# A graph-attention layer over an 8192 x 8192 adjacency matrix: the opening stage, the order of column halves and the distance between transposes and products changed together

### What is the reference?

```python
def reference(x, adj, W, a):             # x: 8192 x 64 f32, adj: 8192 x 8192 int32, W: 64 x 64, a: 128 x 1
    h = maximum(layernorm(x), 0)
    Wh = h @ W
    e = (Wh @ a[:64])[:, None] + (Wh @ a[64:])[None, :]
    e = leaky_relu(e, 0.2)
    scores = where(adj > 0, e, -9e15)
    h_prime = softmax(scores, axis=1) @ Wh
    return x + elu(h_prime)
```

### Which lines change?

It changes these things at once:

- In the preface GpSimd adds the minus means to x, ScalarE forms them, two dummy activations call for the tables of Sqrt and Exp early, and one of the products over TensorE gives minus s, so that `step` takes its bias from Wh. The scaled vector u is formed together with V: Wh has a column of ones.
- V is built in four rounds; rounds 0 and 1 before the first body, rounds 2 and 3 by calls between the steps of the first body's units. The first products wait for the round that they read.
- A body still has 8 units, but they are the first column halves of four blocks and then their second halves, where before it was two blocks with both halves and then two more.
- The product of unit k stands behind the transposes of unit k + 1 instead of k + 2; `codes`, `edges` and the last steps of a body move with it.
- The output of the last body is stored by SyncE instead of GpSimd.

The core of the diff:

```diff
-        adj_v = adj.rearrange("(w p b) j -> w b p j", p=P, b=2)
+        adj_v = adj.rearrange("(i k p b) j -> k b i p j", p=P, b=2, k=KE // 2)
         x_i = x.rearrange("(i w p b) f -> i p w b f", p=P, b=2, w=2)
         out_i = out.rearrange("(i w p b) f -> i p w b f", p=P, b=2, w=2)
 
         def block_and_half(k):
 
-            return k % 2, k % PU // 2
+            return k % KE, k // KE
...
-                def load(w, t):
-                    b, h = block_and_half(t // UT)
-                    col = h * UW + t % UT * TW
-                    sp.dma_start(adj_ring[:, t, :], adj_v[w, b, :, col:col + TW] if isinstance(w, int) else
-                                 adj_v[bass.ds(w, 1), b, :, col:col + TW].rearrange("o p j -> p (o j)"))\
+                def load(i, k, c):
+                    b, h = block_and_half(k)
+                    t = b * UT + c
+                    col = h * UW + c * TW
+                    rows = adj_v[b // 2, b % 2]
+                    sp.dma_start(adj_ring[:, t, :], rows[i, :, col:col + TW] if isinstance(i, int) else
+                                 rows[bass.ds(i, 1), :, col:col + TW].rearrange("o p j -> p (o j)"))\
                         .then_inc(s_adj[t], 16)
 
-                for t in range(RT):
-                    load(0, t)
-                with sp.Fori(1, NW) as w:
-                    for t in range(RT):
-                        sp.wait_ge(s_edge, w * RT + t - RT + 1)
-                        load(w, t)
+                def load_when_free(i, k, c):
+                    sp.wait_ge(s_edge, (i * BU + k) * UT + c - RT + 1)
+                    load(i, k, c)
+                for k in range(BU):
+                    for c in range(UT):
+                        if k < KE:
+                            load(0, k, c)
+                        else:
+                            load_when_free(0, k, c)
+                with sp.Fori(1, NI) as i:
+                    for k in range(BU):
+                        for c in range(UT):
+                            load_when_free(i, k, c)
+                sp.wait_ge(s_res, NI)
+                sp.dma_start(out_i[NI - 1], res[:, :, :].rearrange("p (w b) f -> p w b f", b=2)).then_inc(s_last, 16)
+                sp.wait_ge(s_last, 16)
...
+                for b in range(NR):
+                    if b:
+                        pool.wait_ge(s_xc, b)
+                    pool.wait_ge(s_nm, b + 1)
+                    nc.gpsimd.tensor_tensor(xh[:, out_of(b)], xh[:, out_of(b)],
+                                            stat[:, 1, out_of(b)].unsqueeze(2).to_broadcast([P, RR, F]), ALU.add)\
+                        .then_inc(s_xc, 1)
...
+                pool.wait_ge(s_lo, 2 * NR)
+                x_of(0)
+                for i in range(NI - 1):
                     pool.wait_ge(s_res, i + 1)
                     pool.dma_start(out_i[i], res[:, :, :].rearrange("p (w b) f -> p w b f", b=2)).then_inc(s_out, 16)
 
-                for i in range(NI):
-                    body(i)
-                pool.wait_ge(s_out, 16 * NI)
+                    pool.wait_ge(s_pos, i + 1)
+                    pool.wait_ge(s_out, 16 * (i + 1))
+                    x_of(i + 1)
...
+                nc.scalar.activation(unused[:, 0:1], ones[:, 0:1], ACT.Sqrt).then_inc(s_table, 1)
+                def minus_means(b):
+                    act.wait_ge(s_sum, b + 1)
+                    nc.scalar.activation(stat[:, 1, out_of(b)], stat[:, 0, out_of(b)], ACT.Copy, scale=-1.0 / F)\
+                        .then_inc(s_nm, 1)
...
-                                         bias=ns[:, B:B + 1] if isinstance(B, int) else ns[:, bass.ds(B, 1)],
+                                         bias=(Wh[:, B, 0:1] if isinstance(B, int) else
+                                               Wh[:, bass.ds(B, 1), 0:1].rearrange("p o f -> p (o f)")),
...
+                deviation(3)
+                act.wait_ge(s_norm, 2)
+                nc.scalar.activation(ext[0:F, 2:3], norm2[:, :], ACT.Sqrt, scale=float(F)).then_inc(s_sq2, 1)
+                nc.scalar.activation(unused[:, 1:2], ones[:, 0:1], ACT.Exp).then_inc(s_table, 1)
+                spread(1)
+                act.wait_ge(s_lim, 1)
+                t_all = Wh[:, :, 1]
+                nc.scalar.activation(uu[:, 0], t_all, ACT.Exp, bias=lim[:, 0:1]).then_inc(s_u, 1)
+                nc.scalar.activation(uu[:, 1], t_all, ACT.Exp, bias=lim[:, 1:2], scale=ALPHA).then_inc(s_u, 1)
+                spread(2)
                 spread(3)
-                high_parts(0)
-                act.wait_ge(s_ns, 1)
                 act.wait_ge(s_trow, 4)
                 step(0, 0)
+                high_parts(0)
                 spread(4)
                 spread(5)
+                step(0, 1)
+                copy_unit(0, 0)
                 high_parts(1)
-                step(0, 1)
                 spread(6)
                 spread(7)
-                high_parts(2)
-                high_parts(3)
-                act.wait_ge(s_yy, 2)
-                nc.scalar.activation(ab[:, :], yy[:, :], ACT.Exp).then_inc(s_ab, 1)
-                nc.scalar.activation(umin[:, :], lim[:, 1:2], ACT.Exp, bias=lim[:, 3:4], scale=-1.0)\
+                act.wait_ge(s_code, TWO + 1)
+                step(0, 2)
+                act.wait_ge(s_yy, 1)
+                nc.scalar.activation(ab[:, :], yy[:, :], ACT.Exp, scale=1 - ALPHA).then_inc(s_ab, 1)
+                nc.scalar.activation(umin[:, :], lim[:, 2:3], ACT.Exp, bias=lim[:, 0:1], scale=-1.0)\
                     .then_inc(s_umin, 1)
-                copy_unit(0, 0)
                 act.wait_ge(s_trow, JB // TR)
-                step(0, 2)
 
                 def body(i, first=False, last=False):
                     for k in range(BU):
...
                             copy_unit(i, k + 1)
-                        if k == 1 and not first:
+                        if k == 0 and not first:
                             copy_lows(i - 1, 1)
-                        if k == 5:
+                        if k == 6:
                             copy_lows(i, 0)
+                        if first and k == 1:
+                            high_parts(2)
+                        if first and k == 2:
+                            high_parts(3)
                         if not (last and k + 3 >= BU):
                             step(i, k + 3)
-                        if k == 4 and not first:
+                        if k == 2 and not first:
                             negative_part(i - 1)
...
+                edges(0, 0)
+                dve.wait_ge(s_lim, 3)
...
                 products(0)
-                edges(0, 0)
+                edges(0, 1)
                 low_parts(0)
+                codes(0, 0)
...
                 products(1)
-                edges(0, 1)
+                edges(0, 2)
                 low_parts(1)
...
+                    lead = 3 if first else 2
                     for k in range(BU):
-                        if not (last and k + 2 >= BU):
-                            codes(i, k + 2)
+                        if not (last and k + 1 >= BU):
+                            codes(i, k + 1)
                         find_ups(i, k)
-                        if not (last and k + 3 >= BU):
-                            edges(i, k + 3)
-                        if k == 2 and not first:
+                        if k == 1 and not first:
                             take_sums(i - 1, 1)
                             divide(i - 1)
-                        if k == 5 and not first:
+                        if k == 4 and not first:
                             result(i - 1)
-                        if k == 6:
+                        if k == 7:
                             take_sums(i, 0)
-                dve.wait_ge(s_lo, 2 * NR)
-                dve.wait_ge(s_ab, 1)
+                        if k + lead < (BU if last else BU + 2):
+                            edges(i, k + lead)
+                        if first and k == 0:
+                            products(2)
+                        if first and k == 1:
+                            low_parts(2)
+                            products(3)
+                        if first and k == 2:
+                            low_parts(3)
...
+                def multiply_unit(i, k, first=False):
                     b, h = block_and_half(k)
-                    o = k // PU
-                    sums_of = acc[o][b]
-                    if k % PU == 0:
+                    o = b // 2
+                    sums_of = acc[o][b % 2]
+                    if h == 0 and b % 2 == 0:
                         pe.wait_ge(s_acc[o], ONE + i)
                     pe.wait_ge(s_up, i * BU + k + 1)
-                    pe.sem_inc(s_go, 1)
                     up8, down8 = [m.bitcast(F8).rearrange("p (g q b) -> p g b q", q=P, b=2)
                                   for m in (ups[:, k % 2], codeT[:, k % RC])]
                     for j in range(HB):
                         jb = h * HB + j
```

(109 more changed lines are left out.)

268 lines of the change are left out of this document (107 added, 161 removed).

### What did one profiled run look like?

One profiled execution on the slowest core, in us unless ns is written; L12 is line 12 of the kernel. 1 busy time (PEld: TensorE's weight loads), 2 busy tenths in 40 slices (PEclk: granted clock), 3 DMA queues, 4 the chain that ended last, 5 costly groups with the idle time before them and its releaser, 6 DMA issues.

```text
span 720.2 us, 24610 instructions
## 1 busy us (share of the span) xinstructions
PE 638.5 (89%) x10422; PEld 627.6 (87%) x10422; DVE 625.0 (87%) x640; ACT 633.3 (88%) x361; POOL 36.1 (5%) x47
## 2 busy tenths in 40 slices
PE   5753999999899998999899898989899998999891
PEld 4533999999899898989899898989899898989891
DVE  7897899999898989989898989889898989889851
ACT  5587999999899897989899897989899897989840
POOL 1000000101000010101000010000000000000000
PEclk9985999999999999999999999999999999999996
DMA  9663999999999999999999999999999999999900
GB/s 319 274 244 129 400 423 420 421 419 423 418 422 420 422 418 422 420 422 423 420 421 419 422 419 421 420 422 420 420 422 420 422 418 422 419 422 421 411 26 9
DMA packets 42882, 275.02 MB, mean 382 GB/s; under 512 B 4976, under 2 KB 9072, under 8 KB 10096
## 3 DMA queue, kind: packets, MB, share of 16 engines
q1 hardware_dynamic: 41024, 270.55, 91.1%
q0 software_dynamic: 1536, 4.20, 1.6%
q10 hardware_dynamic: 304, 0.03, 0.0%
HBM read 272.66 MB, written 2.10 MB: 382 GB/s over the span
## 4 chain that ended last, share of the span: by engine, by line
DMA 50%; DVE 19%; ACT 11%; PE 9%; issue 7%; SPq 1%; DVEq 1%; ACTq 0%; POOL 0%
DMA adj_ring<-in_adj 50%; DVE code L432 10%; ACT work L331 8%; PE psum L684 3%; PE psum L682 3%; PE psum L667 2%; DVE code L439 2%; SPq L219 1%; DVE work L445 1%; ACT work L338 1%; ACT trow L305 1%; DVE V L531 1%; DVE lows L402 1%; DVE lows L411 1%; DVE Wh L421 1%
## 5 line engine op out<-in xcount | busy, mean ns | idle before, releaser
L684 PE MATMUL psum<-V,work 128*128 128x130 f16 x4096 | 498.8, 222 | 0.0
L682 PE MATMUL psum<-V,work 128*128 128x130 f16 x4096 | 498.6, 221 | 0.0
L331 ACT ACTIVATE work<-trow,ns 128x4096 int8<-128x4096 f32 x128 | 477.1, 3727 | 0.0
L682 PEld LDWEIGHTS psum<-V,work 128*128 128x128 fp8e4 x4096 | 405.0, 99 | 0.0
L684 PEld LDWEIGHTS psum<-V,work 128*128 128x128 fp8e4 x4096 | 400.9, 98 | 0.0
L432 DVE TENSOR_SCALAR code<-adj_ring 128x4096 uint8<-128x4096 int32 x128 | 294.1, 2298 | 41.9 <-DMA adj_ring<-in_adj 40.3
L667 PE MATMUL psum<-identb,code 128*128 128x128 bf16 x2048 | 139.9, 223 | 52.8 <-DVE code L439 45.4
L667 PEld LDWEIGHTS psum<-identb,code 128*128 128x128 bf16 x2048 | 122.9, 100 | 58.0 <-DVE code L439 45.4
L439 DVE SCALAR_TENSOR_TENSOR code<-work,code 128x1024 int32<-128x1024 int32 x128 | 156.8, 1225 | 15.0 <-ACT work L331 12.6
L338 ACT COPY work<-psum 128x1024 int32<-128x1024 int32 x128 | 130.2, 1017 | 39.2 <-PE psum L667 38.4
L445 DVE TENSOR_SCALAR work<-work 128x1024 int32<-128x1024 int32 x128 | 87.9, 686 | 3.2 <-PE psum L684 3.2
(11 more groups left out here) (77 smaller groups left out, 133.5 us busy)
## 6 DMA issues: line engine op xcount, KB each, us to landing
adj_ring<-in_adj SPq DMA_DIRECT2D x256, 1024.0 KB, 15.4
work<-in_x SPq DMA_DIRECT2D x4, 512.0 KB, 6.1
xg<-in_x POOLq DMA_DIRECT2D x16, 128.0 KB, 6.0
out_y<-res POOLq DMA_DIRECT2D x16, 128.0 KB, 5.9
W<-in_L_gnn_W ACTq DMA_DIRECT2D x2, 16.0 KB, 4.4
a_sb<-in_L_gnn_a ACTq DMA_DIRECT2D x1, 0.5 KB, 5.9
```

The source lines that it names most:

```text
L331: nc.scalar.activation(sign[:, k % 2].bitcast(I8), trow[:, h * UW:(h + 1) * UW], ACT.Sign, bias=ns[:, B:B + 1] if isinstance(B, int) else ...
L682: nc.tensor.matmul(sums_of[:, 0:FP], up8[:, j // 2, j % 2], V[:, jb, 0:FP], start=h == 0 and j == 0, stop=False, skip_group_check=True)
L684: last = nc.tensor.matmul(sums_of[:, FP:2 * FP], down8[:, j // 2, j % 2], V[:, jb, FP:2 * FP], start=False, stop=h == 1 and j == HB - 1, s ...
```

### What were the times without the change?

| what | value |
|---|---|
| time, median of 3 runs (range) | 724.67 us (723.67 to 726.57) |
| the profiled execution: its time, its span | 723.94 us, 720.2 us |
| TensorE busy (matmuls) | 638.5 us (89%) |
| ScalarE busy | 633.3 us (88%) |
| VectorE busy | 625.0 us (87%) |
| GpSimd busy | 36.1 us (5%) |
| DMA | 275.02 MB, mean 382 GB/s over the span |
| adjacency loads | 256 of 1 MB, median 15.4 us from issue to landing |

### What was expected?

The prediction took DMA, at 421 GB/s, to bound the steady part and summed 724.7 - 12 (start) - 5 (end) - 1 (store) to about 706 us, with 697 to 716 us in 8 of 10 cases.

### Did it help?

Run time went down by 2.6%.

| | before | after |
|---|---|---|
| time, median (range) | 725.03 us (723.67 to 726.57, 4 runs) | 706.38 us (705.83 to 707.3, 4 runs) |
| ratio, with its 95% interval | | 0.9743 (0.9721 to 0.9766) |
| the profiled execution: time, span | 723.94, 720.2 us | 705.83, 704.0 us |

The change makes the kernel 18.65 us faster by the medians, and 18.1 us by the two profiled executions, which the traces can take apart. (The 724.67 us given above for the kernel before are the median of the first three of these four runs.)

The account below looks back on a forecast made before the run.

Parts of the forecast that it names:

- The bound: Steady part: bound by DMA at 421 GB/s, 5.06 us a unit; the change moves no byte of this.
- The slack of the other engines: Steady part: engines other than DMA are 94% busy or less and so leave slack.
- The rival: All 128 units: transposes, copy, ups, product no longer hide; 5.2 instead of 5.06 us each, about 737 us; slower given 0.07.
- The start: Start of the kernel: DMA time lost while the ring has no work, 60 to 70 us, is won back; 12 us.
- The readings of the tiles: First units: edges of unit 3 at about 45 us instead of 67.16, of unit 7 near 76 instead of 85.54.
- the load of unit 11: Start: it lands some 12 us earlier than before, at about 83 instead of 94.5 us.
- the stream is unbroken from about there: Start: the adjacency stream runs without a break from about 76 us, where edges of unit 7 should start.
- the early table, the centring off VectorE and the postponed V: Start: Exp's table called early, centring off VectorE and half of V postponed bring edges of unit 3 to about 45 us.
- The end: Behind the last transposes: two products of about 3.75 us instead of three, and last edges less delayed; 5 us.
- The store: Last store: a hardware store in place of the GpSimd one issued at 709.88 us gives about 1 us.

### Why was the prediction right in its sum, and where its steps were off?

The main cause of the gain is that the adjacency stream runs without the gap at the start. Before, the memory moved 2 GB/s between 60 and 70 us, because the load of unit 7 waits for VectorE to have read unit 3, at 67.16 us. After, that reading starts at 48.30 us and the memory moves 243 GB/s in the same stretch. The steady part is bound by DMA at 420 to 421 GB/s in both, so what the stream gains at the start it keeps: 8.1 of the 18.1 us between the two profiled executions. Another 4.6 us are won between the last reading of a tile and the last product, 3.3 us behind the last result because SyncE makes the last store, and 0.2 us in a jump behind it. The remaining 1.9 us lie outside the span of the instructions, and their cause stays open.

The prediction was 706 us and the measured median 706.38 us; its terms taken as written, 724.7 - 12 - 5 - 1, make 706.7 us. Its steps fared as follows.

1. **The bound.** That the steady part is bound by DMA, and that the change moves none of its bytes, was right: 420 to 421 GB/s with a full share from 200 to 600 us in every kernel run here. The slack of the other engines was read too large: the prediction had them 94% busy or less, but its row gives 94.12 us of 97, which is 97%, for TensorE, and 93.70 us, also 97%, for ScalarE. The rival was that a unit gets dearer with one unit less between transposes and products, for a kernel of 737 us. It didn't come about: in the kernel before with this alone the rate stayed 420 to 421 GB/s.

2. **The start: 12 us predicted, 8.1 us measured.** The readings of the tiles were forecast well: unit 3 at about 45 us (48.3), unit 7 at about 76 us (75.56). But the 12 us were more than these give. The prediction had the load of unit 11 land at 83 instead of 94.5 us; 94.5 us is when unit 10 had landed before, and unit 11 landed at 99.5 us before and at 88.6 us after, 10.9 us earlier. At 95 us the stream was 10.7 us ahead. Wrong, too, was "the stream is unbroken from about there". VectorE's `edges` runs three units ahead in the first body and two in the others, so beside unit 7 of the first body there is no `edges`, and 9.5 us lie between those of units 9 and 10 (83.50 and 93.04 us). The ring runs out of free tiles, the memory moves 306, 391 and 243 GB/s from 95 to 104 us, and 2.6 us of the lead are gone. In the changed kernel with `edges` three ahead in all bodies the memory moves 421 to 423 GB/s there and the lead stays 10.5 us. So 2.6 of the missing 3.9 us are lost by the step in the lead, and not by slow engines. The diff showed this step, and the forecast didn't follow it into the second body.

3. **Where the start's gain comes from.** The prediction named the early table, the centring off VectorE and the postponed V, without prices. With V wholly built before the first body the changed kernel took 709.23 us, so postponing half of it is worth 2.9 us. In the kernel before, putting the products one unit behind, and so taking the codes of a unit whose sign wasn't ready from ahead of `edges`, brought unit 3's reading from 67.16 to 62.16 us and the stream 5.1 us forward. So a good part is none of the three named, but the order of VectorE's list in the first units. The shares of the early table and of the centring on GpSimd were not run; the trace shows that Wh is complete at 25.4 us for 27.1 us before, so all the work up to there gives 1.7 us directly. A rough sum, an estimate that takes the parts as adding up, goes by the start of the last reading: of the 8.1 us, products one unit behind with `edges` two ahead gave 3.5 in the kernel before (684.1 for 687.6 us), and postponing V gives 3.2 (682.7 us without it for 679.5). That leaves 1.5 us for the rest.

4. **The end: 5 us predicted, 4.6 us measured, under a condition that the prediction didn't name.** It counted three products behind the last transposes before and two after, and had the last readings less delayed. Both came: from the last transposes to the last product are 12.1 us before and 8.4 us after, and from the last reading to these transposes 5.0 us before and 4.2 us after. But fewer products behind the transposes don't shorten the end by themselves. In the kernel before with the products one unit behind and nothing else, the 12.1 us fell to 8.4 and the 5.0 us grew to 9.8, so that 18.1 us lay between the last reading and the last product, against 17.1 us before. With products one behind and `edges` three ahead, the codes of a unit stand in VectorE's list behind the `edges` of the next unit, which waits for its load. Before, with two behind and three ahead, they follow their own unit's `edges`, and so they do with one behind and two ahead. The end took 12.4 to 13.9 us in the five kernels with one behind and two ahead there, and 16.8 and 18.1 us in the two with one behind and three ahead. One behind and two ahead go together: with two behind, the codes of a unit are called ahead of the `edges` of the same step, and two ahead would come too late for them. The gain of the end is thus bought with the 2.6 us that the lesser lead costs at the second body.

5. **The store: 1 us predicted, 3.3 us measured.** This term was too small by a factor of three. With the last store put back on GpSimd the changed kernel took 709.96 us, 3.6 us more by the medians. The trace tells why the term is larger than a queue's head start. The Trainium skill, "DMA: Bandwidth & Descriptors", section Specifications, has about 1 us to the first byte by GpSimd's path and about 0.6 us by that of SyncE. The last 128 KB agree with that: they took 2.2 us from issue to landing by GpSimd and 1.9 us by SyncE. Most of the gain lies behind the landing, where GpSimd ends its list with an instruction (DRAIN) of 2.7 us that all engines wait for. With SyncE storing last, SyncE's takes 0.007 us, and GpSimd's was over before the last result. From the last result until the engines go on are 5.6 us with GpSimd, in the kernel before and in the changed kernel alike, and 2.3 us with SyncE.

6. **What no step had.** The time exceeds the span of the instructions by 3.6 to 4.4 us in every run of the kernel before and its variants and by 1.7 to 1.9 us in every run of the changed kernel and its variants, the one with the store on GpSimd among them. In the profiled executions that is 1.9 us of gain. It belongs to the change, but to which part isn't known.

So 12 + 5 + 1 = 18 us met 8.1 + 4.6 + 3.3 + 0.2 + 1.9 = 18.1 us: the term of the start was 3.9 us too large, that of the store 2.3 us too small, and some 2 us stood in no term. That the errors cancelled is luck; what rested on the trace were the bound, the readings of units 3 and 7 and the products at the end.

What stays open: the division of the rest of the start's gain between the order of `edges` before the products, the early table and the centring; what the new order of column halves gives or costs, since no run has it alone; and the 1.9 us outside the span.

### What carries over to other kernels?

- Where a stream is the bound, price a change of the start by the time at which each slot of the ring comes free, and follow it until all bodies have their steady form: a lead that changes from one body to the next leaves a hole exactly once.
- In an engine that works through its list in order, a step that waits for a load holds back all steps behind it. Here running further ahead kept the stream's lead at the start and cost 4 us at the end, where the codes of one unit stood behind the reading of the next: use the longer lead in the bulk and the shorter one at the end (705.34 us here, the lowest median of this study, though its interval overlaps that of the change).
- Time the store that ends the kernel for itself, from the last result to the point where all engines go on. Neither the engine's busy time nor the median of all its stores shows it: the median over the 16 stores was 5.9 us from issue to landing before, the last one took 2.2 us, and the price lay behind it.

### What did the runs show of the hardware?

- A store of 128 KB that ends the kernel took 2.2 us from issue to landing in GpSimd's queue and 1.9 us in SyncE's. Behind it GpSimd's closing DRAIN took 2.7 us (in the kernel before and with the store put back), SyncE's 0.007 us. With the store by SyncE the same DRAIN of GpSimd took 4.7 us, but it ran from 680.2 us on, beside the last products.
- One core took 420 to 421 GB/s from memory from 200 to 600 us in all eight kernels. The Trainium skill, "DMA: Bandwidth & Descriptors", section Specifications, has about 358 GB/s for each core where the two cores of a stack share its 716 GB/s; this kernel runs on one core, and these traces show it well above that share.
- The subtraction of the mean over a quarter of x took 1.90 us on GpSimd and 1.23 us on VectorE, and the sums over rows beside it on VectorE took 1.2 us in both kernels, so no slowing of VectorE by GpSimd is seen there.
- GpSimd's instruction for a store is 2.1 us long in the changed kernel (mean of 15) and 0.73 us before (mean of 16), for the same bytes. In the changed kernel all 15 start within 0.4 us of the start of an `edges` on VectorE and end some 0.15 us behind its end (674.88 to 677.03 us beside 674.59 to 676.88 us); before, 14 of the 16 stand beside `codes` and none beside an `edges`. The last store, put back on GpSimd with VectorE idle, took 0.73 us. So it goes with what VectorE does beside it.
- In the changed kernel TensorE is idle between 59 and 62 us, waiting 4.5 us for codes while VectorE is busy throughout, and the granted clock is 0.50, the lower of its two levels (1.2 GHz), from 62 to 68 us. The kernel before has it at 0.50 from 50 to 68 us.
